# The order and the output halves of a convolution's products on TensorE

## What was changed

Four of a group's eight channels stay as they were: each partition half's product is written to the same half of the output partitions. The other four are "turned": the product of one half of the input partitions is written to the other half of the output partitions, in the second bank. The order is such that the products go in pairs that have the same input half and different output halves; from one pair to the next the input half changes and the output half stays. Silu, which was one activation for a group, becomes three: one for the four straight channels and one for each half of the turned ones, which reads one partition half and writes the other.

```diff
+        def half(g):
+            return slice(64 * g, 64 * g + 64)
+
+        def channels(n, turned):
+            ch = n * GRP + BCH * turned
+            return xn[:, :, ch:ch + BCH]
+
+        def convolved(n, turned):
+
+            return psum[:, GB * (n % CSLOT) + turned, 0:BCH * POS].rearrange("p (j c) -> p j c", c=BCH)
...
-                for i in range(GRP):
-                    ch = n * GRP + i
+                for i in range(BCH):
                     for g in range(2):
-                        h = slice(64 * g, 64 * g + 64)
-                        ins = mm(psum[h, GB * (n % CSLOT) + i // BCH, i % BCH:BCH * POS:BCH], toep[h, toep_of(ch), :, ch % TCH],
-                                 xn[h, :, ch], start=True, stop=True)
+                        h = half(g)
+                        for turned in range(2):
+                            ch = n * GRP + BCH * turned + i
+                            o = psum[half(g ^ turned), GB * (n % CSLOT) + turned, i:BCH * POS:BCH]
+                            ins = mm(o, toep[h, toep_of(ch), :, ch % TCH], xn[h, :, ch], start=True, stop=True)
...
-                b = GB * (n % CSLOT)
-                fn(group(xn, n).rearrange("p j (b c) -> p b j c", b=GB),
-                   psum[:, b:b + GB, 0:BCH * POS].rearrange("p b (j c) -> p b j c", c=BCH), ACT.Silu).then_inc(s["sil"], 1)
+                fn(channels(n, 0)[:], convolved(n, 0)[:], ACT.Silu)
+                for g in range(2):
+                    ins = fn(channels(n, 1)[half(g)], convolved(n, 1)[half(1 - g)], ACT.Silu)
+                ins.then_inc(s["sil"], 1)
```

## The computation

```python
def _L0_attn_ref(x, ...):                 # x = layernorm(h): 64 samples, 144 tokens, 256 channels
    L = x.shape[0]
    residual = x * D
    xc = jnp.transpose(x, (1, 2, 0))
    k = _s4_kernel(log_dt, inv_w_real, w_imaginary, B, P, C, L)      # 256 channels, 64 lags
    n = 2 * L
    k_f = jnp.fft.rfft(k, n=n, axis=-1)
    x_f = jnp.fft.rfft(xc, n=n, axis=-1)
    out = jnp.fft.irfft(x_f * k_f, n=n, axis=-1)[..., :L]
    out = jax.nn.silu(jnp.transpose(out, (2, 0, 1)) + residual)
    return out
...
h = h + _L0_attn_ref(_layernorm(h, axis=-1), ...)
h = h + _L0_ffn_ref(_layernorm(h, axis=-1), ...)      # top-k routing, attention, MLP
```

## Where the time went without the edit

| | before |
|---|---|
| median of three runs | 472.21 us |
| profiled execution | 471.52 us, its span 469.5 us |
| TensorE busy | 337.7 us (72%) |
| VectorE busy | 301.6 us (64%) |
| ScalarE busy | 195.8 us (42%) |
| GpSimd busy | 143.7 us (31%) |
| chain that ended last | PE 51%, DVE 26%, POOL 8%, issue 7%, ACT 5% |
| of it, the convolution (line 448) and the builds (line 423) | 14% and 9% |

### Its profile

One profiled execution on the slowest core, in us unless ns is written; L12 is line 12 of the kernel. 1 busy time (PEld: TensorE's weight loads), 2 busy tenths in 40 slices (PEclk: granted clock), 3 DMA queues, 4 the chain that ended last, 5 costly groups with the idle time before them and its releaser, 6 DMA issues.

```text
span 469.5 us, 10964 instructions
## 1 busy us (share of the span) xinstructions
PE 337.7 (72%) x4598; PEld 290.4 (62%) x4598; DVE 301.6 (64%) x782; ACT 195.8 (42%) x462; POOL 143.7 (31%) x156
## 2 busy tenths in 40 slices
PE   0049989799999990003695796558899879989890
PEld 0049779799999980002584555446668657867670
DVE  6966993415223339999897866986836990872502
ACT  2033043744443335776945362153460672251410
POOL 6947252400000009998174193000000300110303
PEclk9999985579999996555967997877999999989996
DMA  4999910000006929911899301100000000000000
GB/s 111 225 377 223 229 29 1 3 1 3 3 3 147 212 50 244 211 40 29 226 350 376 122 2 51 43 1 1 1 1 2 25 1 4 6 19 3 27 0 24
DMA packets 28111, 40.25 MB, mean 86 GB/s; under 512 B 2748, under 2 KB 24478, under 8 KB 25630
## 3 DMA queue, kind: packets, MB, share of 16 engines
q1 hardware_dynamic: 26526, 36.33, 29.0%
q0 software_dynamic: 1536, 3.22, 1.9%
HBM read 19.55 MB, written 20.97 MB: 86 GB/s over the span
## 4 chain that ended last, share of the span: by engine, by line
PE 51%; DVE 26%; POOL 8%; issue 7%; ACT 5%; DMA 2%; SPq 0%; DVEq 0%; POOLq 0%; ACTq 0%
PE psum L448 14%; PE psum L423 9%; PE psum L627 7%; PE psum L616 5%; DVE st L1020 5%; PE psum L398 3%; PE psum L597 3%; POOL work L1396 2%; DMA work<-h_rows,small 2%; PE psum L582 2%; DVE work L1186 2%; PE psum L569 1%; ACT h L781 1%; DVE work L1184 1%; DVE work L1188 1%
## 5 line engine op out<-in xcount | busy, mean ns | idle before, releaser
L448 PE MATMUL psum<-work 64*64 64x72 f32 x1024 | 69.7, 302 | 3.4 <-ACT work L688 3.4
L448 PEld LDWEIGHTS psum<-work 64*64 64x64 f32 x1024 | 65.7, 187 | 3.6 <-issue 3.6
L1418 POOL DMA_INDIRECT out_rows<-work,small x16 | 15.8, 985 | 163.8 <-DVE work L1284 161.1
L1374 POOL TENSOR_TENSOR work<-h,rwb 128x1024 f32<-128x1024 f32 x15 | 34.8, 2361 | 82.8 <-DVE h L1012 82.8
L1012 DVE TENSOR_TENSOR h<-h,work 128x576 f32<-128x576 f32 x32 | 24.3, 758 | 54.7 <-ACT work L697 54.6
L423 PE MATMUL psum<-s4in,shift 64*64 64x64 f32 x1024 | 48.9, 265 | 2.1 <-DVE h L975 2.1
L423 PEld LDWEIGHTS psum<-s4in,shift 64*64 64x64 f32 x1024 | 46.5, 177 | 2.5 <-issue 2.5
L697 ACT ACTIVATE work<-psum 128x576 f32<-128x576 f32 x32 | 20.8, 651 | 44.7 <-PE psum L448 44.7
L616 PE MATMUL psum<-h 128*128 128x272 f32 x128 | 33.1, 414 | 6.4 <-ACT h L744 6.4
L616 PEld LDWEIGHTS psum<-h 128*128 128x128 f32 x128 | 24.7, 197 | 13.9 <-ACT h L744 8.5
L744 ACT ACTIVATE work<-psum 128x256 f32<-128x256 f32 (+1 forms) x40 | 15.2, 384 | 42.5 <-PE psum L554 29.1
(11 more groups left out here) (249 smaller groups left out, 772.9 us busy)
## 6 DMA issues: line engine op xcount, KB each, us to landing
out_rows<-h SPq DMA_DIRECT2D x18, 512.0 KB, 6.6
h<-in_txt SPq DMA_DIRECT2D x16, 512.0 KB, 30.5
h_rows<-h SPq DMA_DIRECT2D x4, 2048.0 KB, 14.3
work<-in_img SPq DMA_DIRECT2D x1, 3072.0 KB, 22.1
work<-in_pos_emb SPq DMA_DIRECT2D x2, 512.0 KB, 24.7
h_rows<-h SPq DMA_DIRECT2D x4, 256.0 KB, 9.0
h<-in_w SPq DMA_DIRECT2D x1, 1024.0 KB, 4.9
work<-in_w SPq DMA_DIRECT2D x1, 1024.0 KB, 5.5
```

What stands on the lines that cost most here:

```text
L448: ins = mm(psum[h, GB * (n % CSLOT) + i // BCH, i % BCH:BCH * POS:BCH], toep[h, toep_of(ch), :, ch % TCH], xn[h, :, ch], start=True, stop= ...
L1374: pool.tensor_tensor(rw_products[:, p, :], h0[:, p, :], row1(rwb[:, :], RW_TILE), ALU.mult).then_inc(s["rwprod"], 1)
```

## On the chip

The kernel now needs 4.2% less time.

| | before | after |
|---|---|---|
| median | 471.82 us (471.39 to 472.57, four runs) | 452.12 us (449.01 to 452.99, four runs) |
| ratio | | 0.9575, 95% interval 0.9534 to 0.9617 |
| profiled execution | 471.52 us, span 469.5 us | 451.39 us, span 449.4 us |
| TensorE busy | 337.7 us | 311.7 us |
| ScalarE busy | 195.8 us | 214.0 us |

The kernel is about 20 us faster, and the convolution stage is where they come from: it went from 81.6 to 59.8 us. What follows it is the same work, moved forward; of the stage's 21.8 us the profiled execution keeps 20.1.

The account below looks back on a forecast made before the run. TensorE was taken to set the pace of the convolution stage; 16 x 0.9 + 16 x 0.7 = 26 us off, less 0.6 us for the longer last activation and partly cold start, gave 448 us, range 444 to 464.

Parts of the forecast that it names:

- The step that failed: Convolution products: pairing them like the builds, same input half and different output halves, carries the overlap over; 61 ns falls to 34.
- The 34 ns forecast for a matmul: Convolution stage: if the builds' overlap carries over, a product falls to 34 ns and a group's 32 to 1.1 us.
- The milder forecast of 455 us: Convolution: nothing overlaps where the input half changes too; a product costs 45 ns, about 17 us are won.
- The limits of the two kinds of group: Convolution groups: with builds 2.98 to about 2.1 us, set by TensorE; without, 2.02 to about 1.3 us, set by ScalarE.
- The stores have slack: Stores: claimed to have slack; no time was given for them in the sum.
- The way to a slower kernel: Convolution: builds overlap only through equal operands; products stay at 61 ns, activations add 0.6 us and waits: 474 us; slower 0.08.

## Looking back

### Why the prediction was right in its number and wrong in its reason

Forecast were 448 us, in a range from 444 to 464; measured were 452.12 us.

**The main cause, as measured.** A quadrant of the array (one input half with one output half, 64 by 64) takes about 127 ns for each recorded matmul of this convolution. The kernel before kept two quadrants at work, 63 ns a matmul; the change gives work to all four, 32 to 34 ns a matmul, and the convolution stage went from 81.6 to 59.8 us. The order of neighbours hardly matters as long as all four take turns:

| quadrants with work | how neighbours differ | granted clock in the groups with builds (0.50 is 1.2 GHz, 1.00 is 2.4 GHz) | ns a matmul inside |
|---|---|---|---|
| 1 | not at all (one half after the other) | 0.50 | 127 |
| 2 | both halves (the kernel before) | 1.00 | 63 |
| 2 | both halves and the PSUM bank | 1.00 | 63 |
| 2 | input half alone | 1.00 | 63 |
| 2 | output half alone | 0.50 (1.00 from 145.5 us, behind the builds) | 63 |
| 4 | output half, then input half (the change) | 1.00 | 33 |
| 4 | both halves, then input half | 1.00 | 34 |

The kernel with one half after the other, straight, took 516.3 us, the two orders in which all four quadrants take turns 452.1 and 448.2 us (the last in one run). By the Trainium skill, "TensorEngine Tiling (Array Packing)", section "Tiling Modes", four 64x64 tiles can load weights and multiply in parallel; the trace agrees, with a matmul every 32 to 34 ns from four quadrants and every 127 ns from one. Its section "PSUM Pressure" says that tiles of different rows can't access one bank at the same time; no run here shows a cost of that, since the order with neighbours of different input halves in one bank ran at 34 ns, and different banks alone gained nothing.

**The step that failed: that the overlap depends on which half neighbours share.** The prediction took 61 ns for a matmul with nothing beside it, and put the builds' 30 ns down to their neighbours, which share the input half and change the output half. Two measurements speak against it. In the kernel before, the 61 to 63 ns were already two quadrants side by side: with one at work a matmul took 127 ns. And with the builds' pattern of halves in the convolution, eight products of one input half in a row, a matmul stayed at 63 ns inside the phase, at either clock. (That kernel took 469.2 us, but a clock of 0.50 up to 145.5 us made its builds slower, so its total proves less than its starts.) So the builds' pace did not carry over; the change reached the same pace with twice as many quadrants. The 34 ns forecast for a matmul was met (32 in 1.09 us) by luck: a build's quadrant takes 59 ns and two are at work, a convolution's takes 127 ns and four are at work, and both come to about 30 ns.

**The milder forecast of 455 us rested on the same step.** It assumed that nothing overlaps where the input half changes, 45 ns a matmul on average. With the input half changing at every product, and all four quadrants taking turns, a matmul cost 34 ns.

**The limits of the two kinds of group: right.** Forecast were 415 ns an activation, 2.1 us for a group with builds, set by TensorE, and 1.3 us for one without, set by ScalarE. Measured were 405 and 411 ns, 1.97 and 1.27 us. With builds TensorE never paused (busy 20.40 of 20.40 us) and ScalarE had 0.1 us to spare in each group. Without them ScalarE worked with gaps of 0.03 us at most and TensorE waited for it; that holds a group at 1.27 us, where 32 matmuls alone need 1.0 to 1.1.

**The term that was missing: 4.5 us given back in two stalls of TensorE beside a store.** Forecast were 24 us off, measured about 20. The periods of the groups alone give 16 x (2.98 - 1.97) + 16 x (2.02 - 1.27) = 28.2 us. From this go two idle stretches of ScalarE of 1.44 and 3.07 us, behind stalls of TensorE of 2.15 and 3.77 us in which it waited for nothing that the profile shows; about 1.5 us because the first groups run at the 0.50 clock, where builds are slower, more often than before; and 0.6 us for the longer last activation. That leaves 21.6 us, and the stage shows 21.8. "The stores have slack" was the wrong sentence: they are not waited for, but the first half of the row store fills 92% of the DMA engines just where TensorE now wants new instructions twice as fast. With that store begun after the last addition and nothing else changed, both stalls vanished, the last addition started 4.65 us earlier and the kernel took 445.2 us. So the store is shown to be the cause. That it holds up TensorE's instructions fits the times: 16 KB instruction packets came 8.0 us apart beside the store, and 256 instructions, one packet, lasted TensorE 4.35 us. In the kernel before they lasted it 128 x 63 ns = 8.1 us, and it had no stall beside the same store, though two packets there lay 10.8 us apart; how far TensorE's instructions reach ahead was not measured.

**The way to a slower kernel did not happen.** It said that the builds overlap only because both of their products read the same operands, that the convolution stays at 61 ns a matmul, and that the kernel takes 474 us. A matmul came to 34 ns. Half of the thought was sound: the builds do have something that the convolution lacks.

**What stays open:** why a quadrant takes 127 ns for a convolution matmul at 2.4 GHz, when it takes 59 ns for a build's (30 in 0.88 us, two quadrants). The stride of the streamed input alone is worth 7 to 8 of 63 ns, that of the weights 1 to 1.5 ns, that of the output nothing. Two strides at once, or the equal operands of a build's two products, were not tried. A single quadrant at a clock of 1.00 wasn't seen; two and four quadrants kept the same pace at both levels.

### What to carry to other kernels

When small matmuls follow each other at twice the time that similar ones take elsewhere in the kernel (63 and 30 ns here), count the quadrants that have work, not the pairs of neighbours: spreading the same matmuls over four instead of two halved the time from one to the next. A faster pattern elsewhere in the kernel is evidence of what is possible, not of why; carry it over with its operands in mind. And when an engine comes to issue twice as fast, look for bulk DMA in that stretch: the instruction packets stand among those of the same DMA engines, and moving one store out of the way was worth as much as a third of what the change had brought.

### What the runs showed of the hardware that was not expected

- The pace of the convolution's matmuls did not depend on the granted clock. In the kernel before 32 of them took 2.08 us at 0.50 and 2.08 us at 1.00; in the changed one 30 took 0.99 us at 0.50 and 32 took 1.09 us at 1.00. The builds scaled with it: 30 in 1.58 us at 0.50, 30 in 0.88 us at 1.00.
- TensorE can be busy in every slice and still be left at the lower level: with one half after the other it was busy 10.00 of 10.00 us in each stretch from 100 to 190 us, at a clock of 0.50 all the time. With two quadrants that share the input half the clock stayed at 0.50 until 145.5 us; with the diagonal pair or all four it rose to 1.00 at 100.0 to 103.2 us, in the third or fourth group, and with two that share the output half at 97.2 us. The orders other than the kernel before and the change were profiled once each.
- Beside the store that fills the DMA engines the instruction packets came 8.0 us apart in the changed kernel, and 6.1 to 8.7 us apart in its other orders; without it, as little as 3.5 us apart.
- Beside the same store each order of the changed kernel had two or three stalls of TensorE, 5.5 to 6.3 us in all, and the kernels with straight outputs had none. The store was moved away in the changed kernel alone.
